# Cross attention of a decoder layer: score terms on two halves of the TensorE array, maxima in pairs of banks, an fp16 shift and the value table on GpSimd

### What does this kernel compute?

```python
qh = (q @ wq.T + bq).reshape(B, Nq, 16, 16).transpose(0, 2, 1, 3)
kh = (k @ wk.T + bk).reshape(B, 77, 16, 16).transpose(0, 2, 1, 3)
vh = (v @ wv.T + bv).reshape(B, 77, 16, 16).transpose(0, 2, 1, 3)
attn = jnp.einsum('bhqd,bhkd->bhqk', qh * SCALE, kh)
attn = jax.nn.softmax(attn, axis=-1)
out = jnp.einsum('bhqk,bhkd->bhqd', attn, vh)
return out.transpose(0, 2, 1, 3).reshape(B, Nq, 256) @ wo.T + bo
```

### Which lines change?

- The key table holds 4 heads in each half of the array: channels 0 to 63 for one set of 4 heads, 64 to 127 for the other (`MQ`, `QH4`). The 616 rows of a half of the heads become two sets of 308, each in 3 chunks of at most 104 rows. A chunk is now eight matmuls with 64 rows of weights each, alternating between the two halves of the array and between two banks.
- The exp takes both banks of a chunk (1,024 columns) in one instruction. The score banks are one pair; only the middle chunk of the first half of the heads goes to the banks of the maxima. Each chunk of the second half waits for the exp of the chunk before.
- The maxima are 8 pairs of two 308-column matmuls, one for each half of the array, and one reduction over both banks; pairs alternate between the banks of the maxima and the work banks.
- The shift is the fp16 negative maximum alone, without the low part. It is written twice, and `IND` lies twice, at partitions 0 and 64; the second copy is made by a DMA.
- The masked value table is made by GpSimd rather than VectorE.
- On ScalarE, the high parts of the router's rows (`rows_hi`) come behind the first exp of the second half, and three weight conversions (`whi`) behind all its exps. On TensorE the loop over the middle sequences is written out.

```diff
-NCH = -(-GK // P)
-LAST = GK - (NCH - 1) * P
+QH4 = HG // 2
+QK = QH4 * KEYS
+CH = 104
+NCH = -(-QK // CH)
+LAST = QK - (NCH - 1) * CH
...
+        def middle(g, m, c):
+            return (m, c) == (0, 1) and not (isinstance(g, int) and g == GROUPS - 1)
+
+        def score_banks(g, m, c):
+            return [MXB[:, 0], MXB[:, 1]] if middle(g, m, c) else SC
+
+        def score_pair(g, m, c):
+            return MXP[:, :] if middle(g, m, c) else SCP[:, :]
+
+        MXQ = [MXP, WKP]
...
+            sp.wait_ge(s["ind_ready"], 1)
+            sp.dma_start(IND[2 * P // 4:3 * P // 4, :], IND[0:P // 4, :]).then_inc(s["ind_in"], 16)
...
+            c1(pool.tensor_tensor(MQ[:, :], MK[:, 0:QH4], MK[:, QH4:HG], ALU.add))
...
-                            KRAW[:, v, m, ds(b, 1), :].broadcast_to([P, HG, KEYS]),
-                            MK[:, :].unsqueeze(2).broadcast_to([P, HG, KEYS]), ALU.mult)
+                            KRAW[:, v, m, ds(b, 1), :].broadcast_to([P, QH4, KEYS]),
+                            MQ[:, :].unsqueeze(2).broadcast_to([P, QH4, KEYS]), ALU.mult)
...
+            def vcur(b):
+
+                pool.wait_ge(s["v_in"], (b + 1) * (64 * DC)).then_inc(s["pool_past"], 1)
+                pool.wait_ge(s["pv_mm"], b * 4).then_inc(s["pool_past"], 1)
+                for m in range(DC):
+                    for c in range(NCH):
+                        rows = CH if c < NCH - 1 else LAST
+                        ins = pool.tensor_tensor(
+                            VCUR[0:rows, m, c].rearrange("p r v (a e) -> p r (v a) e", a=2),
+                            VFLAT[0:rows, m, c].unsqueeze(2).broadcast_to([rows, 2, 4, HD]),
+                            MV[0:rows, c].rearrange("p v a e -> p (v a) e").unsqueeze(1).broadcast_to([rows, 2, 4, HD]),
+                            ALU.mult)
+                ins.then_inc(s["vcur_r"], 1)
...
                 if nextk is not None:
                     kcur(b + 1, nextk)
+                if nextv:
+                    vcur(b + 1)
...
-                act.activation(PB[0:rows, c, :], SC[(m * NCH + c) % 2][0:rows, :], ACT.Exp)\
+                act.activation(PB[0:rows, c].rearrange("p r t -> p (r t)"), score_pair(g, m, c)[0:rows, :], ACT.Exp)\
                     .then_inc(s["exp_r"], 1)
...
                     for c in range(NCH):
                         exps(g, 0, c, first)
-                        if nxt and c < GT:
+                        if nxt:
                             norm_q(g + 1, c)
+                    if nxt:
+                        norm_q(g + 1, GT - 1)
...
+                if out and not nxt:
                     rows_hi(g - 1, 1 - par, b - 1 + par)
                 if nxt:
                     evac_q(g + 1, 1 - par)
                 if attn and nxt:
                     for c in range(NCH):
                         exps(g, 1, c)
-                        if c >= NCH - PIECES:
-                            k = c + 2 * PIECES - NCH
-                            whi(g * (2 * PIECES) + (A_PIECES + k), k % 2, WIN[1], g * 16 + 32)
+                        if c == 0 and out:
+                            rows_hi(g - 1, 1 - par, b - 1 + par)
+                    for k in range(PIECES, 2 * PIECES):
+                        whi(g * (2 * PIECES) + (A_PIECES + k), k % 2, WIN[1], g * 16 + 32)
...
-                for u in range(16):
-                    j, m, half = u // 4, u // 2 % 2, u % 2
+                for u in range(8):
+                    j, m = u // 2, u % 2
...
-                    if not (isinstance(g, int) and g == 0 and u < 2):
-                        pe.wait_ge(s["mx_r"], 16 * g + (u - 1))
-                    pe.matmul(MXB[:, half, 0:GK // 2], QH[:, par, m, j * P:(j + 1) * P],
-                              KCUR[:, ds(bp, 1), m, 0, 4 * half:4 * half + 4].rearrange("p a h k -> p (a h k)"),
-                              start=True, stop=True).then_inc(s["mx_mm"], 1)
+                    if u == 1:
+                        pe.wait_ge(s["ql_r"], 2 * g + 2)
+                    if u >= 2:
+                        pe.wait_ge(s["mx_r"], 8 * g + (u - 1))
+                    for half in range(2):
+                        a, z = half * (P // 2), (half + 1) * (P // 2)
+                        mm = pe.matmul(MXQ[u % 2][:, half * 512:half * 512 + QK], QH[a:z, par, m, j * P:(j + 1) * P],
+                                       KCUR[a:z, bp, m, 0].rearrange("p h k -> p (h k)"), start=True, stop=True)
+                    mm.then_inc(s["mx_mm"], 1)
                     yield
...
+                if m == 0 and c and g == GROUPS - 1:
+                    pe.wait_ge(s["exp_r"], g * (2 * NCH) + c)
+                elif (m, c) == (0, 2):
+                    pe.wait_ge(s["exp_r"], g * (2 * NCH) + 1)
+                elif m == 1 and c:
+                    pe.wait_ge(s["exp_r"], g * (2 * NCH) + NCH + c)
+                banks = score_banks(g, m, c)
+                kk = KCUR[:, bp, m].rearrange("p v h k -> p v (h k)")
+                half = [slice(0, P // 2), slice(P // 2, P)]
+                at = slice(c * CH, c * CH + rows)
+                for r, h in enumerate(half):
+                    i0 = m * GK + r * QK + c * CH
+                    pe.matmul(banks[r][0:rows, :], IND[h, i0:i0 + rows], MT[h, :], start=True, stop=False)
+                for r, h in enumerate(half):
+                    pe.matmul(banks[r][0:rows, :], kk[h, 0, at], QL[h, par, m], start=False, stop=False)
+                for r, h in enumerate(half):
+                    pe.matmul(banks[r][0:rows, :], kk[h, 1, at], QH[h, par, m], start=False, stop=False)
+                for r, h in enumerate(half):
+                    mm = pe.matmul(banks[r][0:rows, :], kk[h, 0, at], QH[h, par, m], start=False, stop=True)
+                mm.then_inc(s["sc_mm"], 1)
...
+                            r, c = j // 2, j % 2 + v
+                            rows = CH if c < NCH - 1 else LAST
+                            w = VCUR[0:rows, m, c, r, v] if o is NUM else MV[0:rows, c, v].rearrange("p a e -> p (a e)")
+                            mm = pe.matmul(o[32 * j:32 * j + 32, :], w, PB[0:rows, c, r, :],
+                                           start=(v == 0), stop=(v == 1))
...
                     if log:
+                        pe.wait_ge(s["exp_r"], g * (2 * NCH) + 2)
                         s3_logits(g - 2)
...
                     for c in range(NCH):
-                        s2_scores(g, par, bp, 1, c, units if c >= 1 else iter(()))
+                        s2_scores(g, par, bp, 1, c)
+                        next(units, None)
+                        next(units, None)
...
-            with pe.Fori(1, B - 1) as b:
+            for b in range(1, B - 1):
...
             def s1_max(g):
...
+                for u in range(8):
+                    j, m = u // 2, u % 2
+                    dve.wait_ge(s["mx_mm"], 8 * g + (u + 1))
+                    dve.tensor_reduce(MX[:, j, m * HG:(m + 1) * HG].rearrange("p (b h) -> p b h", b=2),
+                                      MXQ[u % 2][:, :].rearrange("p (b n) -> p b n", b=2)[:, :, 0:QK]
+                                      .rearrange("p b (h k) -> p b h k", k=KEYS),
                                       AX.X, ALU.max).then_inc(s["mx_r"], 1)
...
+                dve.wait_ge(s["mx_r"], 8 * g + 8)
+                dve.tensor_scalar(MH[:, :, :, 0:HEADS], MX[:, :, :].unsqueeze(2).broadcast_to([P, GT, 2, HEADS]),
+                                  -1.0, None, ALU.mult).then_inc(s["mh_r"], 1)
...
-                if b1 is not None:
-                    dve.wait_ge(s["pv_mm"], 2 * g + 2)
-                    vcur(b1)
```

More of the change, by code:

```diff
@@ L125, in build_decoder @@
         KRAW = sb("KRAW", [P, 2, DC, B, KEYS], F16)
-        KCUR = sb("KCUR", [P, 2, DC, 2, HG, KEYS], F16)
-        VFLAT = sb("VFLAT", [P, DC, NCH, HD], F32)
-        VCUR = sb("VCUR", [P, DC, NCH, 2, 2, HD], F32)
+        KCUR = sb("KCUR", [P, 2, DC, 2, QH4, KEYS], F16)
+        VFLAT = sb("VFLAT", [P, DC, NCH, 2, HD], F32)
+        VCUR = sb("VCUR", [P, DC, NCH, 2, 2, 2 * HD], F32)
         MV = sb("MV", [P, NCH, 2, 2, HD], F32)
         MK = sb("MK", [P, HG], F16)
-        IND = sb("IND", [2 * HEADS, HEADS * KEYS], F16)
+        MQ = sb("MQ", [P, QH4], F16)
+        IND = sb("IND", [P, HEADS * KEYS], F16)
         ID32 = sb("ID32", [P, P], F32)
@@ L164, in build_decoder, with pair @@
         ST = ar(8704, 2 * GTOK).rearrange("p (h t) -> p h t", h=2)
-        PB = ar(0, NCH * GTOK).rearrange("p (n t) -> p n t", n=NCH)
-        XQ = ar(2560, GT * D).rearrange("p (k d) -> p k d", k=GT)
-        XQT = ar(3584, DC * GTOK).rearrange("p (c t) -> p c t", c=DC)
+        PB = ar(0, NCH * 2 * GTOK).rearrange("p (n r t) -> p n r t", n=NCH, r=2)
+        XQ = ar(3072, GT * D).rearrange("p (k d) -> p k d", k=GT)
+        XQT = ar(4096, DC * GTOK).rearrange("p (c t) -> p c t", c=DC)
         X3, X3T = XQ, XQT
[L170 to L175, removed]
+        QH = ar(5120, DC * GTOK, F16).rearrange("p (b c t) -> p b c t", b=2, c=DC)
```

(81 more changed lines are left out.)

43 lines of the change are left out of this document (17 added, 26 removed).

### What does the profiler show before the change?

How to read it: one execution, slowest core, us unless ns; L and a number is a source line. 1 busy time by engine, 2 the same in 40 slices (tenths; PEclk the granted TensorE clock), 3 DMA queues, 4 the chain that set the end, 5 groups by cost and what they waited for, 6 DMA issues and landing times.

```text
span 729.2 us, 13078 instructions
## 1 busy us (share of the span) xinstructions
PE 601.2 (82%) x3152; PEld 308.1 (42%) x3153; DVE 490.9 (67%) x1416; ACT 326.3 (45%) x739; POOL 351.4 (48%) x437
## 2 busy tenths in 40 slices
PE   1896889699899897979899969898778999999910
PEld 0575435232435252524243425555435555555510
DVE  4577436847477565774768565885767677777696
ACT  3853733455656464655556413432223333333340
POOL 4855550715645666466747451435543333333353
PEclk9999979569999898999999989998999999999975
DMA  9902000057000101010101012334664333333398
GB/s 315 303 5 23 0 1 1 1 187 250 1 5 23 37 2 58 4 58 0 58 1 53 7 59 38 81 81 102 144 153 120 86 88 69 78 89 93 69 379 305
DMA packets 93229, 62.49 MB, mean 86 GB/s; under 512 B 68186, under 2 KB 78558, under 8 KB 93056
## 3 DMA queue, kind: packets, MB, share of 16 engines
q1 hardware_dynamic: 85168, 44.04, 22.3%
q0 software_dynamic: 6864, 16.86, 7.0%
q10 hardware_dynamic: 1152, 1.06, 0.6%
HBM read 27.97 MB, written 25.56 MB: 73 GB/s over the span
## 4 chain that ended last, share of the span: by engine, by line
PE 38%; SPq 16%; DVE 14%; issue 11%; ACT 9%; POOL 4%; another core or an unknown queue 4%; DMA 3%; ACTq 0%; POOLq 0%; DVEq 0%
SPq L391 8%; PE bank L1089 4%; PE bank L916 4%; PE bank L1047 3%; SPq L392 3%; SPq L387 3%; PE bank L1069 3%; PE bank L1071 3%; DVE X L1820 2%; PE bank L905 2%; PE bank L1075 2%; PE bank L1073 2%; PE bank L943 2%; PE bank L963 2%
## 5 line engine op out<-in xcount | busy, mean ns | idle before, releaser
L616 POOL DMA_INDIRECT y_rows<-AR,CST x79 | 77.3, 978 | 147.3 <-ACT AR L851 134.9
L514 POOL TENSOR_TENSOR W<-STG,W 128x512 f16<-128x512 f32 (+1 forms) x48 | 55.7, 1162 | 96.9 <-ACT W L657 95.8
L840 ACT ACTIVATE AR<-AR 128x256 f32<-128x256 f32 x79 | 32.9, 417 | 150.2 <-DVE AR L1728 121.2
L575 POOL DMA_INDIRECT xs_rows<-AR,SLOT x64 | 63.3, 989 | 36.5 <-DVE SLOT L1577 18.5
L754 ACT ACTIVATE AR<-bank 128x512 f32<-128x512 f32 (+1 forms) x80 | 47.5, 595 | 66.9 <-PE bank L1075 49.3
L1496 DVE RECIPROCAL AR<-bank 128x512 f32<-128x512 f32 x16 | 53.7, 3354 | 32.9 <-PE bank L1089 31.9
L1482 DVE TENSOR_REDUCE MX<-bank 128x4 f32<-128x308 f32 x128 | 56.7, 475 | 20.6 <-PE bank L1047 11.6
L1047 PE MATMUL bank<-KCUR,AR 128*128 (+1 forms) x128 | 43.6, 345 | 21.7 <-DVE MX L1482 7.8
L1226 PE MATMUL bank<-W,KCUR 128*128 x158 | 61.5, 389 | 0.0
L1227 PE MATMUL bank<-W,KCUR 128*128 x158 | 61.4, 389 | 0.0
L1744 DVE TENSOR_TENSOR AR<-bank,AR 128x256 f16<-128x256 f32 x79 | 33.5, 424 | 35.5 <-ACT AR L844 32.4
(11 more groups left out here) (241 smaller groups left out, 1437.2 us busy)
## 6 DMA issues: line engine op xcount, KB each, us to landing
W<-in_wexp SPq DMA_DIRECT2D x16, 768.0 KB, 5.6
W<-y_rows SPq DMA_DIRECT2D x8, 1024.0 KB, 14.2
X<-in_x SPq DMA_DIRECT2D x4, 1024.0 KB, 12.1
out<-X SPq DMA_DIRECT2D x8, 512.0 KB, 8.5
CST<-in_cst SPq DMA_DIRECT2D x1, 1309.0 KB, 8.6
KCUR<-xs_rows SPq DMA_TRANSPOSE x79
CST<-xs_rows SPq DMA_DIRECT2D x79, 1.0 KB
y_rows<-AR,CST POOLq DMA_INDIRECT x79
```

What stands on the lines that cost most here:

```text
L514: pool.tensor_tensor(w[:, 1], STG[:, q], w[:, 0], ALU.subtract).then_inc(s["w_split"], 1)
L575: pool.indirect_dma_start(xs_rows, bass.IndirectOffsetOnAxis(ap=SLOT[:, par, k, j:j + 1], axis=0), RB[:, par, j, :], None, bounds_check=XS ...
L616: pool.indirect_dma_start(y_rows, bass.IndirectOffsetOnAxis(ap=NIX[:, k:k + 1], axis=0), CY[:, k, :], None, bounds_check=TOPK * NTOK - 1, ...
```

### How long did it take before?

| | |
|---|---|
| time, median of 3 runs | 729.08 us (728.23 to 729.73) |
| profiled execution: time, span | 731.01 us, 729.2 us |
| mean granted TensorE clock | 0.915 of full speed |
| busy: TensorE, VectorE, ScalarE, GpSimd | 601.2, 490.9, 326.3, 351.4 us |
| stretch 290 to 330 us: TensorE, VectorE, ScalarE, GpSimd | 34.73, 27.42, 22.05, 22.06 of 40 us |

### Faster or slower?

The edit saved 3.5% of the run time.

| | before | changed |
|---|---|---|
| time, median of 10 runs | 728.53 us (724.79 to 729.73) | 702.45 us (698.94 to 709.67) |
| ratio, 95% interval | | 0.9652 (0.9617 to 0.9687) |
| profiled execution: span, mean granted clock | 729.2 us, 0.915 | 705.1 us, 0.901 |

The changed kernel is 26 us faster; 39 us were forecast. The first row answers to the earlier trace rows: the groups now follow one another at (383.4 - 140.7) / 7 = 34.7 us. The two others are the groups of instructions that answer to the earlier trace rows.

A forecast was written before the change was run, and what follows sets the result against it. The prediction took TensorE as the busy engine in eight attention groups 37.8 us apart: seven groups give 40 us, the last costs 2.5, the first maxima give 1.5; 729.1 - 39 = 690 us, range 676 to 712.

The forecast's parts named there:

- Maxima in pairs: Second half of the heads: eight pair reductions, 0.8 to 0.95 us each, replace sixteen maxima and no longer hold the value matmuls.
- Scores, first half: First half of the heads: three chunks near 1.06 us replace five; router's wait ends about 4.1 us in, gaining 1.2 us.
- Second half up to the value matmuls: Value matmuls wait for three rounds of chunk, exp and hand-over, about 2.6 us each: 5.5 us less than 13.48.
- the shift's copy: On ScalarE, behind three weight conversions: of 6.7 us gained per group, 5.7 are kept.
- The work ahead of the first group: Outside the groups only the first maxima change; they give back 1.5 us.
- The last group: Last attention group: it has no maxima and waits for each exp, costing 2.5 us.
- GpSimd's value table: On GpSimd: the value table fits in the time that the smaller key table frees.
- the rival in the prediction: Scores: half arrays take turns; 741 us at 0.31 us per matmul, about 708 at full rate; slower given 0.05.
- Half arrays that take turns at full rate: Scores: the two half arrays do not work at the same time but keep full rate; about 708 us.

### Why the prediction had the direction right and the size too large

**What made the kernel faster.** The scores on two half arrays, which TensorE runs at the same time, and on top of them the maxima in pairs. A chunk of eight matmuls takes 0.90 us, so the scores of 8 heads take three times that instead of 5.3 us. With the four matmuls of one half array put ahead of the four of the other, and the second four held back until the first were done, the kernel took 1.043 of the time before instead of 0.965; the same order without the wait left the overlap in place and took 0.975. The chunks and exps were as few in the kernel with the wait, so their smaller number does not carry the gain by itself. The shift without its low part and the value table on GpSimd were not tested by themselves. The Trainium skill (TensorEngine Tiling (Array Packing), Key Properties) says that different tiles of the array can load weights and multiply in parallel; the trace agrees, with pairs of 64-row matmuls that start 4 ns apart and follow each other at 0.21 us.

**Maxima in pairs.** The prediction put most of the gain on them: they would free the value matmuls of the second half. The runs show a gain from them only together with the half arrays. Without the pairs the change gained 1.8%, with them 3.5%; put into the kernel before alone, the pairs gained 0.4%, and together with the new order of ScalarE nothing measurable. In the kernel before, the maxima were one of several waits of like length: with the pairs alone, the value matmuls still started 13.0 us after the first score, since the last exps were not ready, and the run showed 2.54 us of waiting for ScalarE where the maxima had been waited for. The prediction read the 13.5 us from the first score of the second half of the heads to its value matmuls as the maxima's and did not ask what would end them next; the row it read ends with a wait for an exp (0.51 us). In the kernel with the pairs alone results of TensorE also came late at the end of GpSimd's scatters (below), and no run had the pairs alone without that wait.

**Scores, first half.** Forecast 1.2 us less per group up to the router, measured 1.5 us. Right: a chunk took 0.90 us where 1.06 was allowed, and the router's matmuls waited for the exp (0.34 us in one group), as forecast.

**Second half up to the value matmuls.** Forecast 5.5 us less per group, measured 5.0 us. The size is near by luck: two misses cancel. The forecast gave three rounds of chunk, exp and hand-over 2.6 us each; with the scatters split in two runs of four the whole stretch took 6.7 us, 2.2 us a round. The changed kernel's 8.3 us hold 1.5 us more, the wait at the end of the scatters, which was not priced.

**The step that failed: what comes after.** The prediction took the value matmuls of the second half and the output projection at their durations of before, and kept 1 us per group for the shift's copy. The copy cost next to nothing: from the shift's transposes to the first score it is 1.40 us instead of 1.34. Measured over the five groups with router work, the value matmuls up to the shift's transposes took 7.09 us instead of 4.60, and router plus output projection 12.40 instead of 11.01. These 3.9 us against the 1.0 kept are 2.9 us per group, over five groups 14 us, and the forecast was 13 us too large by the medians (15 by the profiled spans; the two groups without the router fell short by 3.0 us together, and the smaller terms below came out 3.3 us better). TensorE did all or part of this work at its lower clock, 1.2 GHz: sixteen mask matmuls took 3.64 us where they take 1.93 at 2.4 GHz, and the output projection 5.39 instead of 3.71 us. At the higher clock the value matmuls up to the transposes took 4.33 us (in the kernel with the scatters split), and router plus output projection 11.09 us (in one of the five groups; 12.6 to 12.8 in the four others). The windows' rows of 40 us within the groups, before and changed (the value behind the five engines is the granted clock), then the changed kernel's stretches ahead of and within the slow value matmuls, and ahead of and within the slow output projection:

```profile
293.00:333.00 40.00, 34.73 (x181) 15.35 (x179) 27.42 (x71) 22.05 (x43) 22.06 (x27) 0.91 0.09 28
```

```profile
293.00:333.00 40.00, 32.98 (x202) 15.38 (x200) 25.54 (x63) 23.98 (x41) 25.74 (x33) 0.87 0.10 33
```

```profile
293.00:303.00 10.00, 5.15 (x46) 2.01 (x44) 6.12 (x10) 5.44 (x9) 6.02 (x7) 1.00 0.27 94
303.40:310.00 6.60, 6.60 (x35) 1.22 (x32) 2.17 (x5) 2.81 (x5) 5.11 (x6) 0.50 0.00 0
310.20:316.90 6.70, 6.11 (x52) 4.27 (x51) 3.93 (x3) 6.28 (x11) 5.73 (x10) 1.00 0.00 0
317.10:320.30 3.20, 3.20 (x9) 2.51 (x8) 2.30 (x20) 1.98 (x4) 0.19 (x1) 0.50 0.00 0
```

Ahead of the slow value matmuls TensorE stood idle for 3.3 us, waiting for an exp. That wait comes from GpSimd's run of eight scatters: with the scatters issued four and four, the wait fell to 0.9 us, sixteen mask matmuls took 1.93 us again and the stretch 4.33 us. The kernel before has the same wait inside the 13.5 us that the prediction read (VectorE and TensorE idle for 1.8 us there), and the prediction dropped it without knowing it. The slow output projection is another matter: it stayed at 5.39 us with the wait gone, and what lowers the clock there was not found. It is not a long idle time: TensorE was busy for 6.11 of the 6.70 us ahead of it, with the clock at 2.4 GHz. And in the kernel with its halves held apart TensorE was busiest, 36.31 of 40 us (matmuls at the lower clock count longer), and the granted clock lowest, 0.84.

**Smaller terms.** The work ahead of the first group gave 3.7 us instead of 1.5; 2.1 us of that lie in the first maxima and their shift. The rest is luck of the two profiled executions: eight projection matmuls ahead of them ran at the lower clock in the kernel before (3.54 us) and at the higher in the changed one (1.99). The last group, with its waits for each exp, cost 1.9 us up to the experts' first matmul instead of 2.5, and the experts' work was 0.5 us shorter. No wait for GpSimd's value table is seen where the change put it.

**What the rival in the prediction would have been.** Half arrays that take turns at full rate were priced at 708 us. Held apart by a wait they took 759 us: the wait itself, 1.13 us for each half of a chunk instead of 0.90 for both, and a lower clock (a mean of 0.868 instead of 0.901) are all in that time, so it is no measure of taking turns at full rate, which no run shows.

**What stays open.** How a run of scatters holds back results of TensorE, for 2 to 3.4 us from the matmuls' recorded start, was not found; the runs show only that the wait moves with it. And no run tried a kernel without the scatters, so the time that this wait costs in all is not known. Splitting them gained about 0.7%: three of the five groups took 33.0 to 33.8 us instead of 36.6 on average, but the two in which GpSimd builds a value table took 38.7 and 41.3 us, as VectorE was held up beside GpSimd. A kernel that splits the scatters and keeps the value table out of that place was not run.

### What carries over to other kernels?

A stretch that one ping-pong seems to set is to be priced by what ends it next: list every wait that ends within a microsecond or two of the longest one, and change the order of the others along with it. Two matmuls of 64 rows on the two halves of the array are worth one of 128 rows in time (here a pair every 0.21 us, and before one matmul every 0.22 us), so a contraction of heads that leaves zeros in the weights can be folded to half its length. Where TensorE gets new gaps, price the work behind them at both levels of its clock: here that took back a third of the gain that was forecast.

### What did the runs show of the hardware?

- Program order does not keep the half arrays apart. With four score matmuls of one half array ahead of four of the other in the program, the first of the second half started 13 ns after the first of the first half, and the eight took 0.91 us. The Trainium skill (TensorE: Matmul & The Clock Gate, The mechanism) has matmuls in strict order of the program, without reordering; here the measurement differs and decides.
- A small VectorE instruction (128x4) lasted 4.44 us beside GpSimd's tensor instructions, with 0.17 us elsewhere; a cast of 128x8 elements lasted 6.68 us. The Trainium skill (SBUF — State Buffer, Who interferes with whom) has one port pair that VectorE and GpSimd share as an exclusive lock; the length of the first agrees with that, and it ended 0.6 us before the last of ten GpSimd instructions.
- Near the end of a run of eight scatters by GpSimd, ScalarE and VectorE stood idle for 2.2 to 3.6 us until they got results of TensorE; with runs of four the wait was gone.
